# Attention and feed-forward written out in full instead of looped on the engines

**Trace summary.** How to read it: one execution, slowest core, us unless ns; L and a number is a source line. 1 busy time by engine, 2 the same in 40 slices (tenths; PEclk the granted TensorE clock), 3 DMA queues, 4 the chain that set the end, 5 groups by cost and what they waited for, 6 DMA issues and landing times. The chain is left out here.

```text
span 3059.3 us, 75613 instructions
## 1 busy us (share of the span) xinstructions
PE 2656.6 (87%) x23812; PEld 1952.5 (64%) x23812; DVE 2230.9 (73%) x4099; ACT 1921.7 (63%) x3679; POOL 1407.6 (46%) x1055
## 2 busy tenths in 40 slices
PE   4999999999999999999999999964888888888654
PEld 3666666666666666666666666643777777777544
DVE  3877767778677786776867868752899999999521
ACT  3777766767667676676766767742556556565411
POOL 3544444443444444343443435435676766767200
PEclk9999999999999999999999999986999999999866
DMA  7131332313323133232332323113222222221399
GB/s 114 39 69 40 69 56 53 58 40 69 61 48 59 40 68 64 46 63 43 62 64 44 63 46 63 40 41 88 75 110 79 86 87 77 110 79 72 123 363 331
DMA packets 607469, 244.99 MB, mean 80 GB/s; under 512 B 448880, under 2 KB 597232, under 8 KB 599280
## 3 DMA queue, kind: packets, MB, share of 16 engines
q1 hardware_dynamic: 597104, 152.08, 24.1%
q0 software_dynamic: 4608, 58.72, 4.8%
q10 hardware_dynamic: 5376, 29.37, 2.5%
HBM read 151.99 MB, written 88.11 MB: 78 GB/s over the span
## 5 line engine op out<-in xcount | busy, mean ns | idle before, releaser
L622 DVE CUSTOM_DVE_ANT_0 neg_scores<-s_ps,mask_sb 128x750 f32<-128x750 f32 x896 | 810.9, 936 | 479.8 <-PE s_ps L430 473.2
L541 ACT ACTIVATE probs_t<-pt_ps 125x384 f32<-125x384 f32 x1344 | 605.4, 484 | 463.3 <-PE pt_ps L440 458.6
L469 PE MATMUL o_ps<-probs_t,values 125*64 125x512 f32 (+1 forms) x3072 | 690.6, 565 | 1.0 <-ACT probs_t L541 1.0
L440 PEld LDWEIGHTS pt_ps<-ident,probs_b 64*125 64x125 f32 x5376 | 333.5, 186 | 369.3 <-issue 369.3
L372 POOL TENSOR_TENSOR att<-att,row_inv 128x512 f32<-128x512 f32 (+1 forms) x128 | 123.8, 967 | 810.1 <-DVE row_inv L648 740.7
L532 ACT ACTIVATE probs_a<-neg_scores,neg_max 128x750 f32<-128x750 f32 x448 | 412.0, 920 | 97.2 <-DVE neg_max L622 90.4
L985 ACT ACTIVATE hid<-up_ps 128x896 f32<-128x896 f32 x256 | 235.4, 920 | 363.5 <-PE up_ps L950 338.4
L1010 DVE TENSOR_TENSOR hid_lo<-hid,hid_hi 128x896 fp32r<-128x896 f32 x256 | 419.0, 1676 | 44.2 <-ACT hid_hi L991 43.3
L440 PE MATMUL pt_ps<-ident,probs_b 64*125 64x64 f32 x5376 | 396.9, 279 | 53.1 <-issue 35.4
L532 ACT ACTIVATE probs_b<-neg_scores,neg_max 128x750 f32<-128x750 f32 x448 | 407.8, 910 | 32.9 <-DVE neg_max L622 32.0
L440 PE MATMUL pt_ps<-ident,probs_a 64*125 64x64 f32 x5376 | 373.4, 271 | 41.6 <-ACT probs_t L541 37.3
(11 more groups left out here) (81 smaller groups left out, 4094.7 us busy)
## 6 DMA issues: line engine op xcount, KB each, us to landing
x_raw<-in_x_dram SPq DMA_DIRECT2D x256, 112.0 KB, 3.0
x1t_scratch<-x1t_sb SPq DMA_DIRECT2D x128, 224.0 KB, 3.2
z_in<-zt_scratch SPq DMA_DIRECT2D x28, 1024.0 KB, 16.6
out_dram<-z_out ACTq DMA_DIRECT2D x112, 256.0 KB, 6.3
values<-in_ctx_dram SPq DMA_DIRECT2D x64, 375.0 KB
keys<-in_ctx_dram SPq DMA_DIRECT2D x256, 92.0 KB
keys<-in_ctx_dram SPq DMA_DIRECT2D x256, 1.8 KB
w_raw<-in_L_ffn_up_dram SPq DMA_DIRECT2D x16, 256.0 KB, 2.7
```

Of the source, the lines that this page charges most:

```text
L440: last = pe.transpose(pt_ps[pt_bank(gg, half)][0:TT, t * DH:(t + 1) * DH], src[rows, t * TT:(t + 1) * TT], ident[rows, rows])
L469: last = pe.matmul(o_ps[rows, 0:width], values[slot][:, t, rows], probs_t[c][gg][:, :, t, :], start=(t == 0), stop=(t == NT - 1))
L541: act.activation(probs_part(j, gg, half), turned_part(gg, half), ACT.Copy).then_inc(pt_act, 1)
L622: dve.tensor_tensor_reduce(out=neg_scores[gg][:, :], in0=s_ps[gg][:, 0:T], in1=mask_sb[:, j, :], scale=-1.0, scalar=3.0e38, op0=ALU.add, o ...
```

**Starting point.**

| what | value |
|---|---|
| median of three runs | 3060.98 us (3060.85 to 3061.52) |
| profiled execution, its own time | 3061.09 us |
| its span | 3059.3 us, 75613 instructions |
| PE busy | 2656.6 us, 87% (x23812) |
| DVE busy | 2230.9 us, 73% |
| ACT busy | 1921.7 us, 63% |
| POOL busy | 1407.6 us, 46% |
| DMA queues of kind "instruction" (q8 and q14) | 3.39 MB and 1.43 MB |
| start of the row-sum matmuls (L453), once a period, from the 32nd period on | 1038.91, 1070.51, 1099.98, 1129.94, 1165.97, 1197.19, 1226.67, 1256.62, 1292.79 us |
| the same at both ends of the loop | 157.89 and 1917.62 us |

**Task.**

```python
# x: (16, 224, 2048), ctx: (16, 750, 512), float32; 32 query heads of 64, 8 key/value heads
def xattn(q, k, v, mask):                       # k = v = ctx
    scores = einsum('bsgrd,btgd->bgrst', q5, k4) / sqrt(64) + mask
    probs = softmax(scores)
    return einsum('bgrst,btgd->bsgrd', probs, v4)
def ffn(t):                                     # 16 blocks of 128 -> 512 -> 128
    t = t[:, perm].reshape(b * l, 16, 128)
    t = gelu(einsum('bhd,hdm->bhm', t, up))
    t = einsum('bhm,hmd->bhd', t, down)
    return t.reshape(b * l, 2048)[:, unperm]
x = x + tanh(g_xattn) * xattn(layernorm(x), ctx, ctx, mask)
x = x + tanh(g_ffn) * ffn(layernorm(x))
```

**Patch.** Both loops become Python loops that write every period, unit and head out. What each engine computes, the order on each engine, the buffers and the waits stay. Counts for semaphores and addresses, which came from loop registers, become constants.

```diff
-        def all_periods(eng, period):
-            for u in range(NPAIR):
-                period(u, u)
-            with eng.Fori(1, B - 1) as b:
-                for n in range(NPAIR):
-                    period(b * NPAIR + n, n)
-            for n in range(NPAIR):
-                period(PAIRS - NPAIR + n, n)
-            period(PAIRS, 0)
+        def all_periods(period):
+            for u in range(PAIRS + 1):
+                period(u, u % NPAIR)
...
-        def run(eng, unit):
-            def pair(hp, first=False):
-                for hh in range(2):
-                    head = hp * 2 + hh
-                    unit(head, hh, 0, first and hh == 0)
-                    unit(head, hh, 1, first and hh == 0)
-                    with eng.Fori(1, NC // 2) as cc:
-                        unit(head, hh, cc * 2, False, even=True)
-                        unit(head, hh, cc * 2 + 1, False, even=False)
-            pair(0, first=True)
-            with eng.Fori(1, H // 2) as hp:
-                pair(hp)
+        def run(unit):
+            for head in range(H):
+                for c in range(NC):
+                    if c < 2:
+                        unit(head, head & 1, c, head == 0)
+                    else:
+                        unit(head, head & 1, c, False, even=(c % 2 == 0))
...
-            with sp.Fori(1, H // 2) as hp:
-                for hh in range(2):
-                    sp.wait_ge(weights_cut, hp * 8 - 4 + 4 * hh)
-                    load_weights(hp * 2 + hh, hh)
+            for head in range(2, H):
+                sp.wait_ge(weights_cut, head * 4 - 4)
+                load_weights(head, head & 1)
...
-            with pool.Fori(1, H // 2 - 1) as hp:
-                head_units(hp * 2, 0)
-                head_units(hp * 2 + 1, 1)
-            head_units(H - 2, 0)
+            for head in range(2, H - 1):
+                head_units(head, head & 1)
```

More of the change, by code:

```diff
@@ L289, in period @@
                     load_values(u + 1, n + 1, 1 - slot)
-            all_periods(sp, period)
+            all_periods(period)
             store_pair(PAIRS - 1, NPAIR - 1)
@@ L407, in _ @@
             split_queries(0, 0)
-            all_periods(pool, period)
+            all_periods(period)
         @block.tensor
@@ L518, in _ @@
             pe.wait_ge(stat_v, STEPS)
-            all_periods(pe, period)
+            all_periods(period)
             pe.wait_ge(att_turned, 2 * PAIRS)
@@ L555, in period @@
                         exponentials(m, 1, probs_of(1, n, j), (slot * NJ + j) * 2 + 1)
-            all_periods(act, period)
+            all_periods(period)
         @block.vector
@@ L723, in _ @@
             dve.wait_ge(mask_in, 64)
-            all_periods(dve, period)
+            all_periods(period)
             dve.wait_ge(x1_stat, PAIRS)
@@ L970, in unit @@
                     go_down(1 - hh if even is None and c == 0 else hh, k - 1, 1 - par, lag=not (first and c == 1))
-            run(pe, unit)
+            run(unit)
             go_down(1, UNITS - 1, 1, lag=True)
@@ L991, in unit @@
                     act.activation(hid_hi[par][:, at, :], hid[par][:, at, :], ACT.Copy).then_inc(hid_hi_done, 1)
-            run(act, unit)
+            run(unit)
         @block.vector
@@ L1026, in unit @@
                     result(1 - hh if back else hh, c + NC - 2 if back else c - 2, k - 2)
-            run(dve, unit)
+            run(unit)
             cut_hidden(UNITS - 1, 1)
```

**After the run.** Faster: a run takes 4.0% less time than it did.

The changed kernel took 2940.1 us, the median of four runs (2936.11 to 2943.27); the kernel before took 3061.25 us beside it. The ratio is 0.9599, with a 95% interval of 0.9581 to 0.9617: 4.0% faster, some 121 us. The profiled execution took 2943.27 us, with a span of 2941.2 us and 64836 instructions, 10777 fewer than before.

A forecast was written before the change was run, and what follows sets the result against it. PE was taken to bound attention, with DVE nearly full in the feed-forward part. From 3061 us, 100 us for attention and 10 us for feed-forward came off: about 2951 us, between 2915 and 2980 us in 8 of 10 cases.

The forecast's parts named there:

- a fetch of code behind TensorE's far jump: Attention, end of each loop pass: PE's idle 1.62 and 2.78 us read as code being fetched anew behind the jump.
- TensorE sets the pace of attention, and straight code keeps up with it: Attention: jump-free periods take 29.5 to 30.0 us with PE busy nearly throughout; the last, already written out, take 29.1 us.
- A jump back costs 6.5 us in its period, 13 times, and often 1.7 us more behind it: Attention loop: jump periods take 36.0 us against 29.5, 85 us over 13 jumps; the next is often 31.2 us.
- At 118.4 us for four periods without a jump, attention gives about 100 us: Attention: 56 periods took 1759.7 us and would take 1657.6 us at that pace, so about 100 us is gained.
- The feed-forward part gives 10 us: Feed-forward part: DVE's waits for the scalar engine allow 43 us at most; 10 us counted, as many come from shared work.
- The loops' bodies were loaded again on every pass already, so that fetches should not grow: Both loops: instruction queues moved 4.82 MB for 75613 instructions, so writing the loops out should add no fetching.
- The way to the other side, straight code fetched too late in the feed-forward part: Feed-forward part: 1.0 us lost in each of 128 units, about 3089 us in all; slower had a chance of 0.04.

**Why the time fell by 121 us, and where the prediction was off.**

The prediction said 2951 us (2915 to 2980), and the kernel took 2940.1 us, 0.9599 of the time before. Its mechanism, a fetch of code behind TensorE's far jump, held. Two terms of its sum were mis-sized with opposite signs, attention 21 us too small and the feed-forward part 10 us too large, so that the small net miss of 11 us is in part luck. One of its arguments was wrong.

The main cause of the gain is that TensorE no longer jumps back, 13 times, to the head of the long attention loop (14 passes of four periods), where the code was not at hand. With the attention loop put back on TensorE alone, the kernel took 3029.2 us, 89 us more than the changed kernel; with it back on all engines it took 3058.2 us, 118 us more. Two further runs say what in the loop costs. With passes of eight periods in place of four, 6 jumps in place of 13, it took 3008.3 us: 7.1 us for a jump. With 65 loops of one instruction added to TensorE's straight code it took 2938.7 us, nothing more: the price is that of a far target and not of jumping.

That the stall is a fetch of instructions is seen in the queues. At each of the 13 jumps, with the loop on TensorE alone, two packets of one instruction queue (q8) start 3.0 to 3.6 us apart, and TensorE goes on after each idle stretch 2.2 to 3.2 us behind the start of one. With TensorE written out, no two of them in attention are closer than 5.1 us. That queue is TensorE's: putting TensorE's loop back raised it from 194 to 229 packets and left the other (q14) at 118, while putting back the loops of the other four streams left q8 at 194 and raised q14 to 188. The Trainium skill, page "Runtime: NRT & Kernel Launch", section "Instruction fetch mechanics", says that a taken branch to a target outside the pages that an engine holds forces a fetch by DMA before execution goes on. The two idle stretches at each jump agree, of 1.1 to 1.6 us and of 2.0 to 2.8 us; so does the free short loop.

*TensorE sets the pace of attention, and straight code keeps up with it: right.* All periods now take 28.9 to 29.6 us, and PE is idle for 29 us of 1860.

*A jump back costs 6.5 us in its period, 13 times, and often 1.7 us more behind it: right in mechanism and about right in size.* Together they made up the prediction's 100 us for attention. The run with longer passes gives 13 x 7.1 = 93 us, and the periods of the two kernels set against each other give 99 us. About half of a jump's price is not the pause itself but the slow matmuls behind it. Behind the 13 jumps the granted clock stood at 0.50 of full (1.2 GHz) for 102 us in all, which is some 51 us lost (an estimate). It fits PE's busy time in attention, which fell by 56 us for the same matmuls; PE's idle time fell by 64 us. With the loop on TensorE alone, the period behind the jump was not lengthened at exactly the five jumps where the low clock was shortest, 3.4 us in place of 6.8 to 10.2.

*At 118.4 us for four periods without a jump, attention gives about 100 us: too little, and this is the term that was mis-sized.* It gave 121 us. Four periods of straight code take 117.0 us, and the 1.4 us between the two paces, over 14 passes, are the 20 us that were missing. Periods in the loop that had no jump took 29.4 to 30.0 us and were taken for straight code, while each is 0.4 us longer than its straight counterpart, 22 to 25 us over 56 periods. The straight pace of 29.1 us stood in the prediction, and it was used as proof that straight code keeps up and not as the pace for the sum. The 0.4 us were not traced to a cause. Looped code works out its counts and addresses from registers, which is the likely one, but no run separates this. They are shared by the streams: such a period is 0.1 us longer with the loop on TensorE alone, 0.1 to 0.2 us with it on the scalar engine alone, and 0.3 us with it on all but TensorE.

*The feed-forward part gives 10 us: wrong, it gave nothing.* With the attention loop put back and the feed-forward part left written out, the kernel took 3058.2 us, 0.9996 of the time before (0.9986 to 1.0006). The prediction took the vector engine's wait for the scalar engine as a pool of up to 43 us, in which jumps had a share. They had none: this wait was 32.5 us in 560 before and 30.9 after.

*The loops' bodies were loaded again on every pass already, so that fetches should not grow: right for attention, wrong for the feed-forward part.* The total of 4.82 MB for 75613 instructions had suggested it for all. By stretches, the looped feed-forward part moved 0.01 MB of instructions in 560 us, the straight one 0.42 MB. So its loops ran from code at hand, and had no such stalls to give back. That the distance of the jump makes this difference is shown on TensorE by the free short loops; for the feed-forward loops themselves it is inferred.

*The way to the other side, straight code fetched too late in the feed-forward part: it did not happen.* That part took 858.9 us before and 859.7 us after, by the trace.

The losses do not add up. TensorE's loop alone costs 89 us, the loops of the other four streams 52 us (29 us of it with the scalar engine's loop alone), and all together 118 us. The likely reason is that the engines jump at about the same point of the work and stand still at once.

**What to carry to other kernels.**

Judge a loop by how far it jumps back and by what its engine does there. Look for idle stretches with the releaser "issue" on the engine that sets the pace, once a pass, and price a jump by whole stretches before and after it, with the slower matmuls behind it. Take the pace of straight code from code that is straight already, not from a quiet pass of the loop. And read the instruction queues by stretch: a short loop that moves no instructions had nothing to give here, though writing it out cost nothing either.

**What the runs showed of the hardware.**

- A far jump back left TensorE idle for 3.1 to 4.5 us in two stretches, with exactly five transposes between them at every jump, before and in each run with TensorE's loop put back. A packet of 16 KB on q8 started 2.2 to 3.2 us before TensorE went on after each stretch. At one jump of the other engines the scalar engine stood still for 1.8 us and the vector engine for 4.3 us.
- After such a pause TensorE's granted clock was 0.50 of full (1.2 GHz) for 3.4 to 10.2 us, though it was busy. This was about half of the price of a jump. Single idle stretches of 1.1 to 1.5 us, at the jumps of the scalar engine's loop alone, were followed by the low level at 3 of 13 jumps.
- The near jump was free: 130 compare-and-branch instructions of 142 ns each (median) on TensorE's stream, 65 of them taken, changed nothing.
- A period that ran in a loop was about 0.4 us longer than the 29 us of straight code, about 1.5%. No single wait stands out: in 300 us of attention (700 to 1000 us), some ten periods, TensorE's waits before transposes came to 6.7 us in 20 times before, put down to the scalar engine's copies, and to 4.3 us in 21 times after.
